# Biases and a residual put into PSUM by ScalarE in place of TensorE products, in a graph-network and LSTM kernel

## The chip, the cores and the metric

The kernel runs on one core of a Trainium2 chip. The metric is the device time of one execution in microseconds. The core's engines work in parallel, each through its own list of instructions in order: TensorE (PE; PEld is its weight load) multiplies into PSUM, VectorE (DVE) and ScalarE (ACT) read and write PSUM and SBUF, GpSimd (POOL) works on SBUF, and SyncE (SP) issues DMAs. Semaphores order them against each other.

## The reference, cut to what matters

The input x has 128 batches of 128 nodes with 128 features; adj is one 128x128 matrix.

```
y  = graph_net_0(x)                     # aggregate, linear, batchnorm, relu, linear, batchnorm
x1 = layernorm(x + y)
h  = relu(adj @ (x1 @ Wg0 + bg0))
h  = relu(adj @ (h  @ Wg1 + bg1))
for p in 1, 2, 3, 4:                    # windows of p time steps, an LSTM over each window
    last = lstm_last(Wih[p-1], Whh[p-1], bih[p-1], bhh[p-1], windows(h, p))
    h[last position of each window] = last
out = layernorm(x1 + h)
```

The kernel computes the first layer as (adj @ x1) @ Wg0 plus a bias term, and the second as adj @ (h @ Wg1 + bias).

## The kernel before

A first part (up to about 135 us) streams all of x through the first graph network with its two batch normalizations. The change touches only its end.

The second part handles the batches in eight groups of 16, four chunks (0 to 3) of four batches each; a chunk is a tile of 128x512. One **turn** of the loop works on three groups at once: thread y does the LSTMs of length 3 and 4 and the final normalization of the group before, thread x the two graph layers and the LSTMs of length 1 and 2 of the current group, and thread w the transposition and first normalization of the next. There is one first turn, six middle turns and one last turn, which does all LSTMs of the last group as well (its steps have a "+").

The order of the work is written out by hand as lists of steps, one list for each engine and kind of turn (PE_LOOP, ACT_LOOP, DVE_LOOP, POOL_LOOP and the same with FIRST and LAST). A step is a kind and a chunk, as lin1.0, or a kind and an LSTM unit: "gates.321.figo" are the gates f, i, g, o of length 3, step 2, half 1. The table AWAY says which steps are not done by VectorE ("a" ScalarE, "p" GpSimd).

The chain of one chunk j lies in one PSUM bank, `ps[:, j, :]`, from end to end:

- norm1 (TensorE) transposes the first network's output, made by yT on ScalarE; sum1 (VectorE) adds it to x; stats1, moments1, apply1 normalize it to x1.
- agg1 (TensorE) multiplies with adj. The result is split into a high and a low half-precision part: a copy "agg1" on ScalarE or VectorE, then Lagg1 on VectorE (line 1196, its operation recorded at 958).
- lin1 (TensorE, lines 752 to 756) puts in the bias by one product of 512 columns, and adds three more products. Copy "lin1" and Llin1 (line 1199) split it again.
- lin2 (lines 759 to 763) is one bias product of 512 columns and twelve of 128. Copy "lin2" and Llin2 split it. agg2 multiplies with adj once more; its parts are the input of the LSTMs.

A bank is free for norm1 of the next group once its reader is done: before, norm1 waits for Llin1 (semaphore rl_d) and lin2 waits for sum1 (y_d), so that the transposition stands between the two layers.

An LSTM unit has input products, hidden products (TensorE), gates and tanh (ScalarE, lines 870 and 883), the products c1 or fc and ig, cell and h (VectorE; some of c1 and fc on GpSimd, lines 1260 and 1265), and the high part hi (L1154, or ScalarE L910) and low part lo (L1158, or GpSimd L1271) of the hidden state. norm2 transposes the result, sum2, stats2, moments2 and apply2 (L1117 on VectorE, L904 on ScalarE) make the output. In the last group the residual x1 is put into PSUM by four products of full precision, "res2" (line 771), and norm2 adds to them.

All matmuls go through the helper at line 571. Records whose tiles are `ps<-bias_x,bias_w` are bias products, `ps<-z,wgh` those of lin1, `ps<-adj_t,z` agg1, and `ps<-z,cst` with 512 columns are the first group's inputs or res2.

## Time and profile before

| | |
|---|---|
| median of 3 runs | 761.74 us (761.59 to 763.02) |
| the profiled execution's own time | 761.58 us |
| its span, first to last instruction | 759.7 us |
| instructions | 15038 |
| busy: TensorE, VectorE, ScalarE, GpSimd | 734.0, 700.5, 648.8, 174.4 us |
| granted TensorE clock, mean | 0.996 of full |

Busy time is the union of an engine's records. TensorE's records overlap, since matmuls are pipelined: the time from the start of one to the start of the next tells what it costs. A wait is idle time of an engine, with the name of what ended it. Two execution times of this kernel can differ by a microsecond or so.

### The profile page before, as it was taken

How to read it: one execution, taken by the hardware profiler on the slowest of the kernel's cores; microseconds unless marked ns; L12 is line 12 of the kernel's file. 1: busy time of each engine (PE TensorE's matmuls, PEld its weight loads, DVE VectorE, ACT ScalarE, POOL GpSimd, SP SyncE). 2: the span in 40 equal slices, each digit the busy share in tenths (PEclk: the TensorE clock that was granted, in tenths of full speed). 3: DMA queues.
4: the chain of work that ended last, by engine and by line, in shares of the span. 5: the costliest groups of instructions: out<-in, count | busy, mean ns of one | idle time of the engine just before them, and what ended most of it. 6: DMA issues, size and time to landing. Idle time of an engine off the chain costs nothing.

```text
span 759.7 us, 15038 instructions
## 1 busy us (share of the span) xinstructions
PE 734.0 (97%) x5398; PEld 488.9 (64%) x5398; DVE 700.5 (92%) x1789; ACT 648.8 (85%) x1343; POOL 174.4 (23%) x167
## 2 busy tenths in 40 slices
PE   8999999999999999999999999999999999999995
PEld 6665444655686567656765686568656865656783
DVE  6999899798999999999999999999999999887798
ACT  6998998698789978996899789978997898798775
POOL 4553000203121402140214021403040304012014
PEclk9999999999999999999999999999999999999998
DMA  6551100101000120012001200120011001000002
GB/s 194 183 178 43 56 1 0 56 1 57 1 2 2 42 70 2 1 43 70 3 1 43 70 2 1 43 70 1 2 50 63 2 1 56 1 1 1 1 2 110
DMA packets 16921, 28.97 MB, mean 38 GB/s; under 512 B 2384, under 2 KB 3536, under 8 KB 16848
## 3 DMA queue, kind: packets, MB, share of 16 engines
q1 hardware_dynamic: 16848, 28.02, 11.3%
q8 instruction: 43, 0.70, 0.4%
q14 instruction: 30, 0.25, 0.1%
HBM read 19.62 MB, written 8.39 MB: 37 GB/s over the span
## 4 chain that ended last, share of the span: by engine, by line
PE 71%; DVE 20%; ACT 4%; POOL 3%; issue 2%; DVEq 0%; ACTq 0%; POOLq 0%
PE ps L571 69%; DVE z L1117 3%; DVE lst_y L1085 3%; POOL lmv_y L1255 3%; DVE z L1213 2%; PE ps L742 1%; DVE lmv_y L1110 1%; DVE gbuf_x L1149 1%; DVE z L1158 1%; ACT gbuf_x L870 1%; ACT z L870 1%; DVE z L958 1%; DVE z L1149 1%; ACT gbuf_y L870 1%; DVE z L1154 1%
## 5 line engine op out<-in xcount | busy, mean ns | idle before, releaser
L571 PE MATMUL ps<-z,W 128*128 128x256 f16 (+2 forms) x1872 | 310.3, 318 | 1.8 <-DVE z L1158 1.2
L571 PEld LDWEIGHTS ps<-z,W 128*128 128x128 f16 x1872 | 177.6, 98 | 104.7 <-DVE z L1158 3.3
L870 ACT ACTIVATE gbuf_y<-ps,gbias 128x256 f32<-128x256 f32 (+1 forms) x252 | 113.3, 497 | 13.0 <-PE ps L571 10.8
L870 ACT ACTIVATE gbuf_x<-ps,gbias 128x512 f32<-128x512 f32 (+2 forms) x194 | 120.2, 660 | 4.6 <-PE ps L571 4.3
L571 PE MATMUL ps<-hst_y,W 128*128 128x256 f16 (+1 forms) x840 | 115.0, 286 | 0.3 <-DVE hst_y L1158 0.3
L870 ACT ACTIVATE z<-ps,gbias 128x336 f32<-128x336 f32 (+2 forms) x178 | 90.7, 561 | 14.0 <-PE ps L571 13.4
L571 PEld LDWEIGHTS ps<-hst_y,W 128*128 128x128 f16 x840 | 81.3, 98 | 23.9 <-DVE hst_y L1158 1.4
L571 PE MATMUL ps<-hst_x,W 128*128 128x512 f16 (+2 forms) x312 | 60.9, 343 | 0.4 <-DVE hst_x L1158 0.2
L571 PE MATMUL ps<-z,hst_x 128*128 128x512 f32 x128 | 55.2, 593 | 0.8 <-ACT z L838 0.8
L571 PE MATMUL ps<-gbuf_y,hst_x 128*128 128x512 f16 x208 | 50.1, 379 | 0.9 <-DVE gbuf_y L958 0.9
L838 ACT ACTIVATE z<-z,bn 128x512 f32<-128x512 f32 x64 | 47.8, 798 | 2.8 <-DVE bn L999 2.8
L571 PEld LDWEIGHTS ps<-hst_x,W 128*128 128x128 f16 x312 | 30.1, 98 | 26.8 <-DVE hst_x L1158 1.6
L958 DVE SCALAR_TENSOR_TENSOR z<-ps,z 128x512 f16<-128x512 f32 x64 | 43.2, 683 | 3.7 <-ACT z L913 1.9
L571 PEld LDWEIGHTS ps<-z,hst_x 128*128 128x128 f32 x128 | 24.1, 190 | 31.6 <-issue 26.4
L1255 POOL TENSOR_TENSOR lmv_x<-lmv_x,minus_half 128x8 f32<-128x8 f32 (+1 forms) x18 | 29.5, 1640 | 62.5 <-DVE lmv_x L1103 62.5
L1149 DVE SCALAR_TENSOR_TENSOR gbuf_x<-gbuf_x 128x512 f32<-128x512 f32 (+2 forms) x57 | 37.0, 650 | 6.5 <-ACT gbuf_x L883 6.4
L1243 POOL TENSOR_TENSOR gbuf_y<-gbuf_y 128x512 f16<-128x512 f32 x32 | 37.0, 1158 | 24.8 <-ACT gbuf_y L803 24.8
L1255 POOL TENSOR_TENSOR lmv_y<-lmv_y,minus_half 128x8 f32<-128x8 f32 (+1 forms) x18 | 32.0, 1776 | 42.7 <-DVE lmv_y L1103 42.7
L975 DVE BATCH_NORM_STATS2 hst_y<-z 128x6 f32<-128x512 f32 x64 | 41.0, 680 | 0.3 <-ACT z L813 0.2
L883 ACT ACTIVATE gbuf_x<-cell_x 128x512 f32<-128x512 f32 (+2 forms) x57 | 34.4, 603 | 6.1 <-DVE cell_x L1142 6.1
L571 PE MATMUL ps<-bias_x,bias_w 128*128 128x512 f16 x85 | 29.2, 380 | 8.4 <-DVE z L958 8.4
L571 PEld LDWEIGHTS ps<-adj_t,z 128*128 128x128 f32 x256 | 30.2, 192 | 6.6 <-ACT gbuf_x L870 5.2
(171 smaller groups left out, 1410.9 us busy)
## 6 DMA issues: line engine op xcount, KB each, us to landing
gbuf_y<-in_xn_dram SPq DMA_DIRECT2D x32, 256.0 KB, 2.8
z<-in_xn_dram SPq DMA_DIRECT2D x32, 256.0 KB, 3.4
out_dram<-z SPq DMA_DIRECT2D x32, 256.0 KB, 2.0
gbuf_x<-in_WihT_dram SPq DMA_DIRECT2D x4, 256.0 KB, 3.1
gbuf_x<-in_WhhT_dram SPq DMA_DIRECT2D x4, 256.0 KB, 3.2
hst_x<-in_W1T_dram SPq DMA_DIRECT2D x1, 128.0 KB, 2.2
hst_x<-in_W2T_dram SPq DMA_DIRECT2D x1, 128.0 KB, 3.0
wg<-in_Wg_dram SPq DMA_DIRECT2D x2, 64.0 KB, 2.6
```

The costliest lines, as they stand in the source:

```text
L571: return pe.matmul(o, w, m, start=start, stop=stop, skip_group_check=True)
L838: a(z[:, h, cols(k)], z[:, h, cols(k)], ACT.Relu, bias=bn1[:, 3, h:h + 1], scale=bn1[:, 2, h:h + 1]).then_inc(r_act, 1)
L870: a(gate_buf(u, q), gate_bank(g, u, q), ACT.Tanh if q == "g" else ACT.Sigmoid, bias=gbias[:, at:at + 1], scale=scale).then_inc(g_a[t], 1)
L883: a(gate_buf(j, "i"), cell[t][:, j.c % 2, 0:j.n], ACT.Tanh).then_inc(tc_a[t], 1)
L958: return v.scalar_tensor_tensor(out=o, in0=full, scalar=scale, in1=high, op0=ALU.mult, op1=ALU.subtract)
L975: v.bn_stats(stats1[:, h, k, :], z[:, h, cols(k)]).then_inc(z_st, 1)
L1085: last = v.bn_stats(lst[t][:, j * CB + b, :], y[:, b * P:(b + 1) * P])
L1117: last = v.tensor_scalar(o[:, at], y[:, at], lmv[t][:, g % 2, 5, k:k + 1], lmv[t][:, g % 2, 6, k:k + 1], ALU.mult, ALU.add)
L1149: v.scalar_tensor_tensor(out=gate_buf(u, "g"), in0=gate_buf(u, "o"), scalar=HS, in1=gate_buf(u, "i"), op0=ALU.mult, op1=ALU.mult).then_inc ...
L1213: v.tensor_tensor(y, ps[:, bank0["y"] + j, :], y, ALU.add).then_inc(y2_d, 1)
L1243: gp.tensor_tensor(xp[:, k % 2, 1, :], x_ring[:, k % UNROLL, :], xp[:, k % 2, 0, :], ALU.subtract).then_inc(xl_p, 1)
L1255: gp.tensor_tensor(lmv[t][:, g % 2, 5, some], lmv[t][:, g % 2, 4, some], minus_half[:, 0:some.stop - some.start], ALU.pow).then_inc(rs_p[t ...
```

## The change

- The bias products of lin1 and lin2 are gone. At the start of the second part two small products make both bias tiles in PSUM bank 6, and ScalarE copies them to SBUF (`seed`). For each chunk ScalarE then copies the tile, four times side by side, into the chunk's bank: seed1 after Lagg1, seed2 after Llin1. lin1 and lin2 wait for these and add to them.
- The four residual products res2 of the last group are gone; ScalarE copies x1 into the bank (seed3).
- norm1 of the next group now waits for Llin2 (sl_d) and so follows the second layer; agg2, and no longer lin2, waits for sum1.
- A matmul's start flag is set for the first of a chunk's four agg1 products only, and likewise in norm2.
- All orders are new. In a middle turn ScalarE has agg1 of all chunks, lin1 of 0 and 2, lin2 of 1 to 3, and other hi steps; GpSimd has nine more steps of c1, fc and lo and two fewer (c1.310 and lo.321, now on VectorE). In the first turn VectorE has one more apply1, in the last one ScalarE one more apply2 (3+).

```diff
--- before.py
+++ after.py
 PE_FIRST = """
-    norm1.0- norm1.1- norm1.2- norm1.3- warm.9 warm.9 agg1.0 agg1.1 agg1.2 lin1.0 agg1.3 lin1.1 lin2.0 lin1.2
-    lin2.1 agg2.0 lin1.3 lin2.2 norm1.0 agg2.1 input.110 agg2.2 norm1.1 lin2.3 input.111 agg2.3 input.112 input.113
...
+    norm1.0- norm1.1- norm1.2- norm1.3- warm.9 warm.9 agg1.0 agg1.1 agg1.2 lin1.0 lin1.1 agg1.3 lin2.0 lin1.2
+    lin2.1 lin1.3 agg2.0 agg2.1 lin2.2 norm1.0 input.110 lin2.3 norm1.1 agg2.2 input.111 agg2.3 norm1.2 input.112
...
 PE_LOOP = """
-    agg1.0 agg1.1 agg1.2 input.310 agg1.3 input.311 input.320 lin1.0 lin1.1 hidden.320 lin1.2 norm1.0 input.321
-    hidden.321 lin2.0 norm1.1 input.330 hidden.330 norm1.2 lin2.1 input.331 lin1.3 hidden.331 norm1.3 lin2.2 agg2.0
-    input.410 lin2.3 input.411 agg2.1 input.420 agg2.2 hidden.420 agg2.3 input.421 hidden.421 input.110 input.430
-    hidden.430 input.111 input.431 hidden.431 input.112 input.113 input.440 hidden.440 input.210 input.441
-    hidden.441 input.211 norm2.0 norm2.1 input.220 hidden.220 norm2.2 norm2.3 input.221 hidden.221"""
+    agg1.0 agg1.1 agg1.2 input.310 agg1.3 input.311 input.320 lin1.0 lin1.1 hidden.320 input.321 hidden.321
+    input.330 lin1.2 lin2.0 hidden.330 lin2.1 norm1.0 lin1.3 input.331 hidden.331 norm1.1 input.410 lin2.2 lin2.3
+    agg2.0 agg2.1 input.411 input.420 norm1.2 hidden.420 agg2.2 norm1.3 input.421 hidden.421 agg2.3 input.430
+    hidden.430 input.110 input.111 input.431 hidden.431 input.112 input.440 input.113 hidden.440 input.210
+    input.441 hidden.441 input.211 norm2.0 norm2.1 input.220 hidden.220 norm2.2 norm2.3 input.221 hidden.221"""
 PE_LAST = """
...
-    hidden.440+ res2.0+ input.441+ hidden.441+ norm2.0+ res2.1+ norm2.1+ res2.2+ norm2.2+ res2.3+ norm2.3+"""
...
+    hidden.421+ norm2.2 input.430+ norm2.3 hidden.430+ input.431+ hidden.431+ input.440+ hidden.440+ input.441+
+    hidden.441+ norm2.0+ norm2.1+ norm2.2+ norm2.3+"""
 ACT_FIRST = """
-    yT.0- yT.2- yT.3- yT.0 yT.1 apply1.0- apply1.1- apply1.2- agg1.1 agg1.2 lin1.0 agg1.3 lin1.1 lin2.0 lin2.1
...
+    yT.0- yT.2- yT.3- yT.0 apply1.0- apply1.1- yT.1 agg1.0 agg1.1 seed1.0 agg1.2 seed1.1 lin1.0 seed1.2 seed2.0
+    agg1.3 seed2.1 seed1.3 lin1.2 lin2.1 seed2.2 agg2.0 agg2.1 lin2.2 seed2.3 yT.2 gates.110.igo lin2.3 tanh.110
...
 ACT_LOOP = """
-    gates.310.igo gates.311.igo agg1.1 agg1.2 tanh.310 agg1.3 yT.0 lin1.0 tanh.311 gates.320.fi lin1.1 gates.320.g
-    yT.1 gates.320.o tanh.320 yT.2 gates.321.fig lin2.0 gates.321.o gates.330.fi tanh.321 gates.330.go yT.3 lin2.1
...
+    gates.310.i agg1.0 gates.310.go agg1.1 gates.311.igo seed1.0 tanh.310 seed1.1 tanh.311 lin1.0 agg1.2
+    gates.320.figo seed2.0 yT.0 agg1.3 gates.321.figo tanh.320 seed1.2 seed1.3 tanh.321 lin1.2 seed2.1
+    gates.330.figo yT.1 lin2.1 tanh.330 seed2.2 yT.2 hi.330 gates.331.figo seed2.3 gates.410.i tanh.331 gates.410.g
+    lin2.2 hi.331 yT.3 gates.410.o tanh.410 gates.411.igo lin2.3 tanh.411 gates.420.figo agg2.0 tanh.420 agg2.1
+    gates.421.fig agg2.2 gates.421.o agg2.3 tanh.421 gates.430.figo gates.110.igo hi.421 gates.111.ig tanh.110
...
 ACT_LAST = """
...
-    gates.431+.figo gates.440+.fig tanh.431+ gates.440+.o hi.431+ tanh.440+ gates.441+.figo tanh.441+ apply2.0
-    apply2.1 apply2.0+ apply2.1+"""
...
+    gates.420+.o seed3.0+ tanh.420+ gates.421+.figo seed3.1+ hi.420+ tanh.421+ gates.430+.figo seed3.2+ tanh.430+
+    gates.431+.fig hi.430+ gates.431+.o tanh.431+ gates.440+.figo hi.431+ tanh.440+ hi.440+ gates.441+.figo
+    tanh.441+ seed3.3+ apply2.0 apply2.1 apply2.0+ apply2.1+ apply2.3+"""
 DVE_FIRST = """
...
-    moments1.3-.a moments1.3-.b moments1.3-.c agg1.0 moments1.3-.e Lagg1.0 apply1.3- Lagg1.1 Llin1.0 Lagg1.2
...
+    moments1.3-.b moments1.3-.c moments1.2-.e apply1.2- moments1.3-.e apply1.3- Lagg1.0 Lagg1.1 Lagg1.2 Llin1.0
...
 DVE_LOOP = """
-    agg1.0 Lagg1.0 Lagg1.1 h.310 hi.310 lo.310 Lagg1.2 h.311 Lagg1.3 Llin1.0 hi.311 ig.320 Llin1.1 cell.320 lo.311
-    sum1.0 stats1.0 h.320 lin1.2 ig.321 hi.320 lo.320 fc.321 Llin1.2 cell.321 sum1.1 fc.330 stats1.1 h.321 ig.330
-    cell.330 moments1.0.a hi.321 sum1.2 Llin2.0 h.330 hi.330 Llin1.3 moments1.0.b fc.331 ig.331 lo.330 cell.331
...
+    Lagg1.0 c1.310 Lagg1.1 h.310 hi.310 lo.310 h.311 Llin1.0 hi.311 ig.320 lin1.1 Lagg1.2 cell.320 Llin1.1 Lagg1.3
+    ig.321 h.320 cell.321 hi.320 lo.320 h.321 lin2.0 Llin1.2 Llin2.0 ig.330 hi.321 cell.330 sum1.0 Llin2.1 h.330
+    lo.321 lin1.3 Llin1.3 stats1.0 ig.331 cell.331 sum1.1 h.331 lo.331 Llin2.2 h.410 hi.410 lo.410 stats1.1
+    moments1.0.a h.411 sum1.2 Llin2.3 moments1.0.b ig.420 hi.411 cell.420 sum1.3 moments1.0.c agg2.0 h.420 hi.420
+    stats1.2 agg2.1 agg2.2 moments1.0.e ig.421 cell.421 apply1.0 agg2.3 ig.430 apply1.1 h.421 lo.421 c1.110
...
+    c1.210 h.440 fc.441 hi.440 ig.441 lo.440 h.210 moments1.1.e cell.441 sum2.0 sum2.1 h.441 stats2.0 lo.210 hi.441
+    stats2.1 moments2.0.a moments2.0.b moments2.0.c h.211 fc.220 ig.220 hi.211 moments2.0.e sum2.2 sum2.3 cell.220
+    stats2.2 stats2.3 h.220 moments2.1.a moments2.1.b fc.221 ig.221 moments2.1.c cell.221 lo.220 h.221 moments2.1.e
+    hi.221 lo.221 apply2.2 apply2.3"""
 DVE_LAST = """
...
-    moments2.0+.c moments2.1+.a apply2.2 moments2.1+.b stats2.2+ moments2.1+.c moments2.0+.e moments2.2+.a
-    stats2.3+ moments2.2+.b moments2.1+.e moments2.2+.c moments2.3+.a apply2.3 moments2.3+.b moments2.3+.c
-    moments2.2+.e apply2.2+ moments2.3+.e apply2.3+"""
...
+    moments2.2+.a moments2.2+.b moments2.0+.e moments2.2+.c stats2.3+ moments2.3+.a moments2.1+.e moments2.3+.b
+    moments2.2+.e moments2.3+.c apply2.3 moments2.3+.e apply2.2+"""
 POOL_LOOP = """
-    c1.310 c1.311 fc.320 lo.321 moments1.0.d fc.420 fc.421 lo.420 fc.430 moments1.1.d c1.211 lo.441 moments2.0.d
-    lo.211 moments2.1.d"""
+    c1.311 fc.320 lo.311 fc.321 fc.330 lo.330 fc.331 c1.410 c1.411 fc.420 lo.411 moments1.0.d lo.420 fc.421 fc.430
+    lo.110 moments1.1.d c1.211 lo.441 moments2.0.d lo.211 moments2.1.d"""
...
 AWAY = {
-    "c1": {"p": {"211", "310", "311"}},
-    "fc": {"p": {"320", "420", "421", "430", "430+", "431+"}},
-    "hi": {"a": {"112", "113", "210", "211", "220", "310+", "311+", "330+", "410", "411", "420", "420+", "421+", "430+", "431+"}},
-    "lo": {"p": {"211", "310+", "321", "420", "430+", "441", "441+"}},
+    "c1": {"p": {"211", "311", "410", "411"}},
+    "fc": {"p": {"320", "321", "330", "331", "420", "420+", "421", "421+", "430", "431+"}},
+    "hi": {"a": {"113", "210", "220", "321+", "330", "330+", "331", "410+", "411+", "420+", "421", "430", "430+", "431", "431+", "440+"}},
+    "lo": {"p": {"110", "211", "311", "320+", "321+", "330", "411", "411+", "420", "420+", "421+", "441", "441+"}},
     "x1h": {},
     "x1l": {},
-    "agg1": {"a": {1, 2, 3}},
-    "lin1": {"a": {0, 1, 3}},
-    "lin2": {"a": {0, 1, 2, 3}},
-    "apply1": {"a": {"0-", "1-", 2, "2-", 3}},
-    "apply2": {"a": {0, "0+", 1, "1+"}},
+    "agg1": {"a": {0, 1, 2, 3}},
+    "lin1": {"a": {0, 2}},
+    "lin2": {"a": {1, 2, 3}},
+    "apply1": {"a": {"0-", "1-", 2, 3}},
+    "apply2": {"a": {0, "0+", 1, "1+", "3+"}},
...
-        bias2_x = sb("bias2_x", [P, CB, P], F16)
+        bias2_x = sb("bias2_x", [P, P], F16)
+        seed = sb("seed", [P, 2, P])
...
+            mm(ps[:, 6, 0:P], bias1_w[:], bias1_x[:, 0, :], True, True)
+            mm(ps[:, 6, P:2 * P], bias2_w[:], bias2_x[:], True, True).then_inc(seed_t, 1)
+
+            def node_products(o, stat, mov, j):
 
                 for b in range(CB):
...
-                            pe.wait_ge(rl_d, chunk_no(g - 1, j))
+                            pe.wait_ge(sl_d, chunk_no(g - 1, j))
...
                     elif kind == "lin1":
 
-                        pe.wait_ge(vl_d, chunk_no(g, j))
-                        mm(o, bias1_w[:], bias1_x[:, :, :].rearrange("p b c -> p (b c)"), True, False)
+                        pe.wait_ge(seed1_a, chunk_no(g, j))
                         mm(o, wgh[:, 0, 0, :], opB[:, j, 0, :], False, False)
                         mm(o, wgh[:, 0, 1, :], opB[:, j, 0, :], False, False)
                         mm(o, wgh[:, 0, 0, :], opB[:, j, 1, :], False, True).then_inc(lin1_t, 1)
                     elif kind == "lin2":
 
-                        pe.wait_ge(rl_d, chunk_no(g, j))
+                        pe.wait_ge(seed2_a, chunk_no(g, j))
+                        paired_products(o, opA[:, j, :, :], wgh[:, 1, :, :], False).then_inc(lin2_t, 1)
+                    elif kind == "agg2":
+
+                        pe.wait_ge(sl_d, chunk_no(g, j))
                         if gw is not None and gw > 1:
                             pe.wait_ge(y_d, chunk_no(gw - 1, j))
-                        mm(o, bias2_w[:], bias2_x[:, :, :].rearrange("p b c -> p (b c)"), True, False)
-                        paired_products(o, opA[:, j, :, :], wgh[:, 1, :, :], False).then_inc(lin2_t, 1)
-                    elif kind == "agg2":
-
-                        pe.wait_ge(sl_d, chunk_no(g, j))
                         paired_products(o, opB[:, j, :, :], adjh, True).then_inc(agg2_t, 1)
-                    elif kind == "res2":
-
-                        pe.wait_ge(y2_d, g * GCH + j + 1)
-                        mm(ps[:, bank0["y"] + j, :], ident, x1[:, g % 3, cols(j)], True, False)
                     elif kind == "norm2":
 
                         o = ps[:, bank0["y"] + j, :]
                         t = "x" if late(g) else "y"
                         pe.wait_ge(*done("lo", lo_s, g, unit(4, 4, j // 2, t)))
-                        if not late(g):
+                        if late(g):
+                            pe.wait_ge(seed3_a, j + 1)
+                        else:
                             pe.wait_ge(g_a[t], gate_count(g, unit(4, 4, 1, t), BANK_GATE[j]))
                         for b in range(CB):
                             r, k = divmod(j * CB + b, BI)
                             of = [by_time(H[:, g % 2, part, :])[:, r, :, k] for part in range(2)]
-                            mm(o[:, b * P:(b + 1) * P], of[0], idh[:], not late(g), False)
+                            mm(o[:, b * P:(b + 1) * P], of[0], idh[:], b == 0 and not late(g), False)
...
+            act.wait_ge(seed_t, 1)
+            a(seed[:, :, :], ps[:, 6, 0:2 * P].rearrange("p (l c) -> p l c", l=2), ACT.Copy).then_inc(pre_a, 1)
+            act.wait_ge(pre_a, 5)
             act.wait_ge(bn2_d, BN_STEPS)
+
+            def put_bias(j, layer):
+                return a(ps[:, j, :].rearrange("p (b c) -> p b c", b=CB),
+                         seed[:, layer, :].unsqueeze(1).to_broadcast([P, CB, P]), ACT.Copy)
...
+                    elif kind == "seed1":
+                        act.wait_ge(vl_d, chunk_no(g, j))
+                        put_bias(j, 0).then_inc(seed1_a, 1)
+                    elif kind == "seed3":
+                        act.wait_ge(*apply_done("apply1", x1_s, g, j))
+                        act.wait_ge(y2_d, g * GCH + j + 1)
+                        a(ps[:, bank0["y"] + j, :], x1[:, g % 3, cols(j)], ACT.Copy).then_inc(seed3_a, 1)
+                    elif kind == "seed2":
+                        act.wait_ge(rl_d, chunk_no(g, j))
+                        put_bias(j, 1).then_inc(seed2_a, 1)
...
-                    bias_operand(2, tmp[:, 1, :], bias2_x, 4, 5, CB)
+                    bias_operand(2, tmp[:, 1, :], bias2_x, 4, 5, 1)
```

## Rows read from the trace of the kernel before

**Rows 1.** The page, parts 1 and 4: busy share; the chain that ended last

```profile
PE 734.0 (97%) x5398; PEld 488.9 (64%) x5398; DVE 700.5 (92%) x1789; ACT 648.8 (85%) x1343; POOL 174.4 (23%) x167
...
PE 71%; DVE 20%; ACT 4%; POOL 3%; issue 2%; DVEq 0%; ACTq 0%; POOLq 0%
```

**Rows 2.** Windows, two middle turns: us, busy us (instructions) of each engine, clock, DMA

```profile
332.90:408.80 75.90, 73.96 (x574) 51.45 (x574) 72.85 (x192) 65.58 (x143) 17.15 (x15) 1.00 0.08 29
560.20:635.80 75.60, 73.79 (x574) 51.49 (x574) 72.84 (x192) 65.46 (x143) 17.14 (x15) 1.00 0.08 29
```

**Rows 3.** Timeline of TensorE at lin1.0 and lin1.1: start us, us, what, [idle before]

```profile
342.66 0.39 PE L571 MATMUL ps<-bias_x,bias_w 128*128 128x512 f16 x1 [1.40 <-DVE z L958]
...
343.53 0.38 PE L571 MATMUL ps<-bias_x,bias_w 128*128 128x512 f16 x1
```

**Rows 4.** Waits in one middle turn: us in total, times, longest us

```profile
PE ps L571 <- DVE z L958: 1.4, 1, 1.4
PEld ps L571 <- ACT gbuf_x L870: 1.1, 2, 0.9
```

**Rows 5.** Groups of ScalarE by shape, whole span: xcount | busy us, mean ns

```profile
L870 ACT ACTIVATE gbuf_y<-ps,gbias 128x256 f32<-128x256 f32 x154 | 66.4, 473 | 2.1 <-PE ps L571 0.5
...
L883 ACT ACTIVATE gbuf_x<-cell_x 128x512 f32<-128x512 f32 x48 | 30.3, 632 | 4.8 <-DVE cell_x L1142 4.8
...
L887 ACT ACTIVATE yT<-z,bn 128x512 f32<-128x512 f32 x31 | 25.4, 821 | 7.4 <-DVE bn L999 5.6 <-PE ps L571 1.6
...
L913 ACT ACTIVATE z<-ps 128x512 f16<-128x512 f32 x24 | 13.7, 603 | 1.7 <-PE ps L571 1.7
```

**Rows 6.** Timeline of VectorE at the end of turn 2

```profile
337.93 3.35 DVE L1117 TENSOR_SCALAR z<-z,lmv_y 128x128 f32<-128x128 f32 x8
...
341.91 0.69 DVE L958 SCALAR_TENSOR_TENSOR z<-ps,z 128x512 f16<-128x512 f32 x1
```

**Rows 7.** Line L1117 in one middle turn: duration ns min/median/max, first and last start

```profile
L1117 DVE TENSOR_SCALAR z<-z,lmv_y x8: 334/338/957, 337.9 to 340.9; 128x128 f32<-128x128 f32 x8
L1117 DVE TENSOR_SCALAR z<-z,lmv_x x8: 336/340/348, 367.8 to 377.4; 128x128 f32<-128x128 f32 x8
```

**Rows 8.** Timeline of GpSimd in the stretch of rows 6

```profile
338.39 0.90 POOL L1260 TENSOR_TENSOR cell_y<-gbuf_y 128x336 f32<-128x336 f32 x1 [1.64 <-ACT gbuf_y L870]
339.78 0.90 POOL L1260 TENSOR_TENSOR cell_y<-gbuf_y 128x336 f32<-128x336 f32 x1 [0.49 <-ACT gbuf_y L870]
```

**Rows 9.** Groups of GpSimd by shape in one middle turn

```profile
L1260 POOL TENSOR_TENSOR cell_y<-gbuf_y 128x336 f32<-128x336 f32 x2 | 1.8, 898 | 2.1 <-ACT gbuf_y L870 2.1
...
L1271 POOL TENSOR_TENSOR hst_x<-z,hst_x 128x512 f16<-128x512 f32 x1 | 1.1, 1147 | 0.0
```

**Rows 10.** Timeline of all engines where the first normalization starts

```profile
134.81 0.27 DVE L999 TENSOR_SCALAR bn<-bn,mv,v 128x1 f32<-128x1 f32 x1
...
134.91 1.04 PE L571 MATMUL ps<-z,cst 128*128 128x512 f32 x2
...
135.12 0.81 ACT L887 ACTIVATE yT<-z,bn 128x512 f32<-128x512 f32 x1 [5.60 <-DVE bn L999]
...
135.99 0.38 PE L571 MATMUL ps<-cst,yT 128*128 128x128 f32 x1
```

**Rows 11.** Timeline of the first group's chain, VectorE and TensorE

```profile
146.25 1.36 DVE L1117 TENSOR_SCALAR z<-ps,lmv_x 128x128 f32<-128x128 f32 x4
...
146.51 0.38 PE L571 MATMUL ps<-bias_x,bias_w 128*128 128x512 f16 x1
```

**Rows 12.** Timeline of TensorE near the end

```profile
741.27 1.02 PE L571 MATMUL ps<-z,cst 128*128 128x512 f32 x2
742.13 1.47 PE L571 MATMUL ps<-z,W 128*128 128x256 f16 x12
```

**Rows 13.** Timeline of the last applies, ScalarE and VectorE

```profile
751.46 2.90 ACT L904 ACTIVATE z<-ps,lmv_y 128x128 f32<-128x128 f32 x8 [1.39 <-DVE lmv_y L1110]
...
755.83 1.36 DVE L1117 TENSOR_SCALAR z<-ps,lmv_y 128x128 f32<-128x128 f32 x4
```

132 lines of the change are left out of this document (60 added, 72 removed).

## The prediction

> **What bounds the kernel now.** I read the page first: TensorE is busy 97% of the span and makes 71% of the chain that ended last, VectorE 20% [rows 1]. A busy share on TensorE proves little, because matmuls overlap, so I looked at what its instructions do between two waits. A middle turn, from one agg1.0 to the next, takes 75.6 to 75.9 us; in one of 75.9 TensorE is busy 73.96, VectorE 72.85, ScalarE 65.58 and GpSimd 17.15 us [rows 2], and all six look alike. Then the timeline: lin1.0 starts at 342.66 and lin1.1 at 343.53, with four 512-column products between, so 0.87/4 = 0.217 us each; one record lasts 0.38 to 0.39 us, but the next product starts after 0.217 [rows 3]. TensorE issues without pause wherever it doesn't wait. So a product of 512 columns that is removed is worth 0.217 us there, not 0.38, and not nothing.
>
> What is left are waits. The list of waits of that turn has two that matter: 1.4 us for a VectorE result (the low half Lagg1.0, needed by lin1.0) and 1.1 us in two pieces for ScalarE's last gates before agg1 [rows 4]. TensorE sets the pace; VectorE, with 72.85 of 75.9 us, runs close behind and decides these waits.
>
> **Bias products, middle turns.** A turn has four for lin1 and four for lin2: 8 x 0.217 = 1.73 us off TensorE, which stands in line behind the same wait as the products after it (the wait is in front of the bias product), so nothing hides it. Six turns: 10.4 us.
>
> **Seeds on ScalarE.** Eight copies of 128x512 a turn, SBUF to PSUM. No row shows ScalarE writing PSUM. The nearest rows are its plain copy out of PSUM, 0.603 us, its tanh from SBUF to SBUF, 0.632, and its yT with scale and bias operands, 0.821 [rows 5]. I take 0.60, the plain copy, and keep 0.60 to 0.82. ScalarE also takes agg1.0 and gives up one copy each of lin1 and lin2 (net one copy less, 0.6); its high-half copies stay eight. So ScalarE goes from 65.6 to 65.6 + 4.8 - 0.6 = 69.8 us a turn, 71.5 at the dear end: still under TensorE's 73.96 - 1.73 = 72.2. ScalarE: Activation LUTs, in its step-by-step section, says of the Trainium skill that a ScalarE write to PSUM is faster than one to SBUF; no row of this kernel shows one, and by it the seeds would lie at or under the cheap end.
>
> **The wait at lin1.0.** In queue order ahead of it: VectorE finishes apply2.2 and apply2.3 (337.93, 3.35 us), copies agg1.0 out, then makes Lagg1.0 at 341.91 and lin1.0 starts at 342.66 [rows 6, 3]. The change puts agg1.0 on ScalarE (0.7 us sooner for Lagg1.0) and adds a seed between Lagg1.0 and lin1.0 (0.6 us and a hand-over later): about even. But among those eight apply instructions the longest took 0.957 us where the median is 0.338, while none of the first normalization's took more than 0.348 [rows 7]; GpSimd's two c1 products, 0.90 us each, lie inside the same 3.35 us [rows 6, 8]. I read that as two apply instructions held, one by each product, for 0.957 - 0.338 = 0.6 us. After the change c1.310 is on VectorE, behind Lagg1.0, and c1.311 comes after gates that ScalarE reaches later. Up to 1.2 us of hold go. Against it stand ScalarE's new steps ahead of seed1.0 (six gates, two copies). Behind a waiting seed1.0 stand tanh.310, seed1.1 and tanh.311, and the hidden product of step 320 waits for those. I take 0.3 us a turn off this wait, bounds 1.4 us less (all of it gone) and 1.1 us more (hand-over, seed and 0.4 us of lateness on later seeds).
>
> **Work moved off VectorE.** A turn's VectorE order loses 16 steps and gains 10: 192 instructions become 186, at the mean of 72.85/192 = 0.38 us that is 2.3 us less. GpSimd's products of gates and low halves go from 11 to 18 a turn, at 0.90 to 1.15 us [rows 9] some 6.3 to 8 us more: 25 of 75 us, no bound by itself. GpSimd can hold VectorE, as above; that is the third rival. Taken in the forecast at zero net: relief of 2.3 us against new holds.
>
> **norm1 behind lin2, agg2 behind sum1.** Transpositions now wait for Llin2 and agg2 for sum1. In the new order four to eight other products stand between each such pair; following the chains through the new queues with the lengths of the rows, I find each operand ready 0.1 to 0.4 us ahead of its product. Cost zero, with 0.1 us per thin place if cover is lost.
>
> The middle turns thus fall by 1.73 + 0.3 = 2.0 us, 12.0 in all. Bounds 0.6 and 3.1 us a turn (the two bounds of the wait, held to 1.1 less and more).
>
> **The start.** ScalarE now waits for two seed products behind the last of the first inputs, copies them out, and waits for that copy, before its first yT. Today the last first input starts at 134.91, the normalization's scale and bias are ready at 134.81 + 0.27 = 135.08, yT.0 starts at 135.12 and its transposition at 135.99 [rows 10]. A 512-column product in full precision holds TensorE 0.86 us (worked out under the last turn), so the two short seed products follow at 135.77 and end about 0.3 later; ScalarE's 256-column read of PSUM takes 0.473 [rows 5]; yT.0 starts near 136.6. That is 1.45 us later, and yT.0 leads to the statistics, so everything behind moves: +1.45 (1.2 to 1.8). In the first group's chain VectorE now does apply1.2 and apply1.3 (1.36 us each, the second from 146.25 today [rows 11]) ahead of Lagg1.0, then lin1.0 needs its seed: the second would start near 145.0, Lagg1.0 end 2.0 us later and the seed at 147.6, against a lin1.0 at 146.51 today. Seven bias products that no longer stand before input.110 give back 7 x 0.11, half their length, as the chain binds there at least as much as TensorE. Say +0.35, in all +1.8 (1.0 to 2.6).
>
> **The last turn.** 8 x 0.217 = 1.7 us of bias products. Of the four residual products, two passes each, res2.0 stands ahead of the last LSTM products: the next product starts 742.13 - 741.27 = 0.86 us after it [rows 12]. The others stand between the last normalizations, where the end is VectorE's: 2.6 us in all. Now the tail: today VectorE's apply2.3+ ends last, at 755.83 + 1.36 = 757.19, while ScalarE's two end at 754.36 [rows 13]. Afterwards ScalarE takes apply2.3+ as a third, 1.45 us (2.90/2) more, so its end would be 755.8 on today's clock, 1.3 us before 757.19; VectorE, rid of it, ends no later. Together -3.9 (-3.0 if VectorE's statistics keep the end, -5.0 if apply2.3+ leaves whole, 2.6 + 1.36 and 1.0 for VectorE's other lost steps).
>
> **Sum.** +1.8 - 12.0 - 3.9 = -14.1. The profiled execution took 761.58 us (span 759.7 and 1.9 around it), 0.16 under the median of 761.74. 761.6 - 14.1 = **747.5 us**.
>
> **Rivals.** *ScalarE's queue comes late.* Each seed is one more hand-over between VectorE and TensorE, in a queue that is filled to 69.8 of about 74 us. If the wait at lin1.0 grows by the seed, 0.6, instead of shrinking by 0.3, a turn gains only 1.73 - 0.6 = 1.1: 6.7 + 3.9 - 1.8 = 8.8, so 752.8 us. For it: the seeds wait for VectorE in a strict queue, with gates behind them. Against: ScalarE idles 10 us a turn now. Chance 0.20.
>
> *The products were cover.* If TensorE waits for the same VectorE results at the same moments, each removed product only lengthens the next wait; turns stay at 75.7, the last turn's 1.7 is lost too: 761.6 + 1.8 - 2.2 = 761.2 us. For it: VectorE's 72.85 us a turn. Against: 2.5 us of waits against 74 us of issue, and VectorE's load falls. Chance 0.06.
>
> *Slower: GpSimd holds VectorE.* The mechanism is in the trace: apply2 instructions that start with a GpSimd product end with it [rows 6, 7]. VectorE without the six instructions and the two old holds has 72.85 - 2.3 - 1.2 = 69.4 us; seven more products (nine moved in, two out), each holding it h, make 69.4 + 7h. Start and tail bring -2.1 us, 0.35 a turn, so slower overall begins at 76.05, h = 0.95 us: every one must hold VectorE for its whole length. At the 1.147 us of the longest product the turn is 77.4, and 6 x 1.7 - 2.1 gives 769.7 us. Against: the two products beside apply2 cost 0.6 us each, and if all seven did, 69.4 + 4.2 = 73.6 us would still be a gain. Chance 0.07. Perfetto Trace Analysis in the Trainium skill, under Optimizing Scalar/DVE Operations, says that GpSimd and VectorE share a read port, so that moving work between them might not help; the two held apply2 instructions agree. By it the move alone would give VectorE nothing, 71.6 us a turn, and at most the 0.3 us from the wait would be lost, 749.3 us.
>
> **Chances and range.** The forecast (742 to 751) has 0.62, a better one (both waits vanish) 0.05, the rivals 0.20, 0.06 and 0.07. 0.2% of 761.7 is 1.5 us, about what a measurement can tell from no change. Faster: 0.62 + 0.05 + 0.20 = 0.87; same 0.06; slower 0.07. The range goes from three microseconds gained a turn (761.6 - 18.6 - 3 + 1.8 = 741.8) to 0.6 gained a turn with the dear start and the small tail (761.6 - 3.6 - 3.0 + 2.6 = 757.6): 741.5 to 758.
>
> **What would show it.** Turns of about 73.7 us from one agg1 to the next, with TensorE busy near 72; seeds of 0.60 us on ScalarE; a yT.0 that starts 1.4 us later than today; VectorE under 71 us a turn; agg1 to lin1.0 waits of about 1.1 us; a last store some 4 us closer to the last agg1. The forecast is wrong if seeds take over 0.8 us, if TensorE shows new waits on ScalarE's seeds in the middle of a turn, or if VectorE records stretch beside GpSimd's new products.

## The result, and the profile after

The changed kernel takes 739.87 us (median of 4 runs, 739.25 to 740.97), the one before 762.37 beside it; the ratio is 0.9707, 95% interval 0.969 to 0.9724. The forecast was 747.5 us and its range began at 741.5: the direction was right, the gain more than half as large again as forecast, and outside the range. The profiled execution took 739.25 us, its span is 737.5. Of all executions reported below one, of the kernel with one added wait on GpSimd, took 1981 us and is left out; every other lies within 0.2% of its kernel's median.

From the start of a turn's agg1.0 to that of the next, in TensorE's timelines:

| stretch | before | after | measured | forecast |
|---|---|---|---|---|
| start to the first agg1.0 | 143.83 | 145.13 | +1.3 | +1.45 |
| first turn | 39.27 | 39.36 | +0.1 | +0.35 |
| six middle turns | 452.7 | 433.4 | -19.3 | -12.0 |
| last turn to the end | 123.9 | 119.6 | -4.3 | -3.9 |
| span | 759.7 | 737.5 | -22.2 | -14.1 |

Seven of the eight missing microseconds are in the middle turns. The page of the kernel after, busy time and the chain that ended last:

```profile
PE 716.3 (97%) x5328; PEld 478.3 (65%) x5328; DVE 671.2 (91%) x1741; ACT 675.6 (92%) x1403; POOL 228.5 (31%) x221
...
PE 57%; DVE 24%; ACT 12%; issue 3%; POOL 2%; DMA 0%; POOLq 0%; SPq 0%; ACTq 0%; DVEq 0%
```

Windows over the same two middle turns as [rows 2] (length, then busy time of TensorE, its weight loads, VectorE, ScalarE and GpSimd):

```profile
328.60:400.90 72.30, 72.08 (x567) 50.01 (x567) 68.23 (x186) 68.64 (x150) 24.30 (x22) 1.00 0.09 30
545.60:617.90 72.30, 72.08 (x568) 50.00 (x567) 68.23 (x187) 68.67 (x150) 24.28 (x22) 1.00 0.09 31
```

VectorE fell by 4.6 us, from 72.85, where the forecast had 2.3 for the moved steps and used none of it; TensorE by 1.9. The time in which TensorE idles fell too, from 1.94 to 0.22 us (75.90 less 73.96, 72.30 less 72.08), so a turn gained about as much from waits as from TensorE's work. At the seam of the turn, the timeline that answers to [rows 3, 6, 8]:

```profile
333.35 2.14 DVE L1134 TENSOR_SCALAR z<-z,lmv_y 128x128 f32<-128x128 f32 x8
...
335.40 0.69 DVE L975 SCALAR_TENSOR_TENSOR z<-ps,z 128x512 f16<-128x512 f32 x1
...
336.06 1.20 POOL L1277 TENSOR_TENSOR cell_y<-gbuf_y 128x336 f32<-128x336 f32 x1 [3.89 <-ACT gbuf_y L877]
...
336.27 0.63 ACT L865 ACTIVATE ps<-seed 128x512 f32<-128x512 f32 x1
...
336.96 0.33 PEld L572 LDWEIGHTS ps<-z,wgh 128*128 128x128 f16 x3 [0.23 <-ACT ps L865]
336.96 1.28 PE L572 MATMUL ps<-z,wgh 128*128 128x512 f16 x4
...
337.85 0.11 PEld L572 LDWEIGHTS ps<-z,wgh 128*128 128x128 f16 x2 [0.56 <-ACT ps L865]
```

The weight load of lin1.0 before:

```profile
342.65 0.10 PEld L571 LDWEIGHTS ps<-bias_x,bias_w 128*128 128x128 f16 x1 [1.74 <-DVE z L958]
```

The last applies take 2.14 us in place of 3.35 [rows 6]: each of the eight is 340 to 345 ns, none 957 [rows 7], because GpSimd's product now begins at 336.06, when VectorE is past them. Lagg1.0 starts 2.05 us behind the first apply, not 3.98; the seed follows it at once; and the product of lin1.0 at 336.96 shows no wait, where it had 1.4 us [rows 4]. Its weight load waits 0.23 us, not 1.74, and what ends that wait is now the seed; at lin1.1 (337.85) it is 0.56 us, for a seed again. The two largest waits of TensorE's weight loads that are left in that turn come from ScalarE, the second from seeds (us in total, times, longest):

```profile
PEld ps L572 <- ACT gbuf_y L877: 1.2, 5, 0.5
PEld ps L572 <- ACT ps L865: 1.0, 3, 0.6
```

ScalarE's groups by shape (count, busy us, mean ns): seeds, the tanh from SBUF to SBUF, the copy out of PSUM, the copy from SBUF to SBUF.

```profile
L865 ACT ACTIVATE ps<-seed 128x512 f32<-128x512 f32 x64 | 38.5, 613 | 1.1 <-DVE z L1216 1.0
L890 ACT ACTIVATE gbuf_x<-cell_x 128x512 f32<-128x512 f32 x48 | 31.0, 645 | 4.5 <-DVE cell_x L1159 4.0 <-DVE cell_x L1143 0.5
...
L920 ACT ACTIVATE z<-ps 128x512 f16<-128x512 f32 x32 | 19.1, 598 | 0.4 <-PE ps L572 0.3
...
L917 ACT ACTIVATE z<-gbuf_x 128x512 f16<-128x512 f32 x16 | 10.0, 626 | 0.3 <-DVE gbuf_x L1166 0.3
```

A seed is 0.613 us, close to the forecast's 0.60. Where the first normalization starts (against [rows 10]), the seed products follow the last first input by 0.88 us, the copy takes 0.38, and yT.0 starts at 136.43, 1.31 later than before. Counted from the start of the last first input, which itself comes at 134.73 to 136.10 in the 20 traces of this document, yT.0 starts 1.61 behind it in place of 0.21, so 1.40 later:

```profile
134.82 1.04 PE L572 MATMUL ps<-z,cst 128*128 128x512 f32 x2
...
135.70 0.28 PE L572 MATMUL ps<-bias_x,bias_w 128*128 128x128 f16 x2
...
136.01 0.38 ACT L860 ACTIVATE seed<-ps 128x256 f32<-128x256 f32 x1 [6.58 <-PE ps L572]
136.43 0.81 ACT L894 ACTIVATE yT<-z,bn 128x512 f32<-128x512 f32 x1
```

And at the end (against [rows 13]) ScalarE's three applies end at 734.00, VectorE's last at 733.74:

```profile
729.51 4.49 ACT L911 ACTIVATE z<-ps,lmv_y 128x128 f32<-128x128 f32 x12 [0.58 <-DVE lmv_y L1127]
...
732.38 1.36 DVE L1134 TENSOR_SCALAR z<-ps,lmv_y 128x128 f32<-128x128 f32 x4
```

### The profile page after: what moved, and what is told of

Read it like the earlier page. It is cut to its first block, busy times and chain, and to the rows that moved or that the text cites. A ratio compares the mean times of both kernels' runs of the same rounds, so it can differ in the third digit from the quotient of the medians.

```text
span 737.5 us, 14973 instructions
## 1 busy us (share of the span) xinstructions
PE 716.3 (97%) x5328; PEld 478.3 (65%) x5328; DVE 671.2 (91%) x1741; ACT 675.6 (92%) x1403; POOL 228.5 (31%) x221
## 4 chain that ended last, share of the span: by engine, by line
PE 57%; DVE 24%; ACT 12%; issue 3%; POOL 2%; DMA 0%; POOLq 0%; SPq 0%; ACTq 0%; DVEq 0%
PE ps L572 56%; DVE lst_y L1102 3%; ACT gbuf_y L877 2%; DVE z L1230 2%; ACT z L877 2%; DVE z L1175 2%; POOL lmv_y L1272 2%; DVE gbuf_x L1166 2%; PE ps L746 1%; DVE cell_x L1159 1%; ACT z L911 1%; DVE cell_x L1143 1%; ACT gbuf_x L890 1%; ACT gbuf_x L877 1%; DVE cell_y L1159 1%
## 5 line engine op out<-in xcount | busy, mean ns | idle before, releaser
L877 ACT ACTIVATE z<-ps,gbias 128x336 f32<-128x336 f32 (+2 forms) x178 | 87.6, 563 | 7.2 <-PE ps L572 6.8
L1166 DVE SCALAR_TENSOR_TENSOR gbuf_y<-gbuf_y 128x256 f32<-128x256 f32 (+1 forms) x70 | 35.0, 500 | 9.2 <-ACT gbuf_y L890 8.6
L1282 POOL TENSOR_TENSOR gbuf_y<-gbuf_y,cell_y 128x336 f32<-128x336 f32 (+1 forms) x28 | 23.1, 825 | 53.6 <-ACT gbuf_y L877 53.6
```

Source lines behind the costliest of these rows:

```text
L877: a(gate_buf(u, q), gate_bank(g, u, q), ACT.Tanh if q == "g" else ACT.Sigmoid, bias=gbias[:, at:at + 1], scale=scale).then_inc(g_a[t], 1)
L1166: v.scalar_tensor_tensor(out=gate_buf(u, "g"), in0=gate_buf(u, "o"), scalar=HS, in1=gate_buf(u, "i"), op0=ALU.mult, op1=ALU.mult).then_inc ...
L1282: gp.tensor_tensor(gate_buf(u, "f"), gate_buf(u, "f"), cell[t][:, u.c % 2, 0:u.n], ALU.mult).then_inc(fc_s[t]["p"], 1)
```

## The experiments

Below, "a turn" is the mean of the six middle turns of the profiled run: 75.45 us before, 72.23 after. A **held** instruction is a VectorE record that took at least 60 ns more than the lower quartile of its line and shape in that run. A middle turn (the fourth agg1.0 to the fifth) has five of them before, 2.81 us too long in all, and one after, 0.46. Their sums come from the records of the trace. In the diffs, "..." stands for the parts of an edit that are left out: changes of the lists that follow from it, declarations, or the same edit at the second layer.

**The orders without the seeds.** The changed kernel, with products in place of the seeds of both layers:

```diff
-                        pe.wait_ge(seed1_a, chunk_no(g, j))
+                        pe.wait_ge(vl_d, chunk_no(g, j))
+                        mm(o, bias1_w[:], bias1_x[:, :, :].rearrange("p b c -> p (b c)"), True, False)
...
```

> The changed kernel's orders, with both biases put in by products again (64 products of 512 columns) and no seed1 or seed2 on ScalarE; seed3 and the making of the bias tiles stay. Theory: of the 3.4 us that a middle turn lost, 1.73 are the eight products and the rest are two waits at the seam of two turns that the new orders shorten, whoever puts in the bias. Then the products cost 64 x 0.217 = 13.9 us, less about 0.5 us a turn in which TensorE waits for seeds now: 748 to 754 us, turns of 73.3 to 74.1 us, and no wait over 0.6 us at lin1.0. Rival: the seam's waits are short because ScalarE puts in the bias ahead of TensorE; then they come back and the turn is near 75.7 us, 758 to 763 us.

Measured: 748.22 us, ratio 0.9817 (0.9803 to 0.9832), 73.44 us a turn. This is what the theory said. The orders alone, with the moves between engines that belong to them, bring 2.0 us a turn, the exchange of products for seeds 1.2.

**No bias at all, in the new orders.** As above, without the product:

```diff
-                        pe.wait_ge(seed1_a, chunk_no(g, j))
-                        mm(o, wgh[:, 0, 0, :], opB[:, j, 0, :], False, False)
+                        pe.wait_ge(vl_d, chunk_no(g, j))
+                        mm(o, wgh[:, 0, 0, :], opB[:, j, 0, :], True, False)
...
```

> The changed kernel without the eight seeds of a turn and with no products in their place; the output lacks both layers' bias. It shows what the seeds cost where they are. Theory (the changed orders with products were 1.1 us a turn slower, not 1.74, so the seeds give back 0.5 to 0.6 us a turn in waits): turns of 71.5 to 71.9 us, 735 to 738 us. Rival (the seeds cost nothing in these orders): turns of 72.1 to 72.4 us, 739 to 741 us.

Measured: 737.1 us, ratio 0.9665 (0.9649 to 0.9681), 71.95 us a turn. So in the new orders the products are worth 1.50 us of their 1.74, and the seeds give back 0.29. The theory had twice that.

**No bias at all, in the old orders.** In the kernel before:

```diff
-                        mm(o, bias1_w[:], bias1_x[:, :, :].rearrange("p b c -> p (b c)"), True, False)
-                        mm(o, wgh[:, 0, 0, :], opB[:, j, 0, :], False, False)
+                        mm(o, wgh[:, 0, 0, :], opB[:, j, 0, :], True, False)
...
```

> The kernel before, in its own orders, without the bias products of both layers and with nothing in their place: the output lacks both layers' bias. It shows what the 1.74 us of products a turn are worth there. Theory (VectorE sets the pace of the old turn): turns of 75.0 to 75.7 us, 757 to 761 us. Rival, the prediction's own step (TensorE sets it): turns of 74.0 us and 1.7 us off the last, 749 to 752 us.

Measured: 756.84 us, ratio 0.9931 (0.9916 to 0.9946), 74.79 us a turn. Only 0.66 of the 1.74 us a turn are gained, a little more than the theory allowed and far from the rival's 1.7; the rest turns into waits. Its window and its longest wait of TensorE:

```profile
332.30:407.45 75.15, 72.82 (x567) 50.37 (x567) 72.72 (x192) 65.60 (x143) 17.14 (x15) 1.00 0.09 29
```

```profile
PE ps L571 <- DVE z L956: 1.4, 1, 1.4
```

TensorE is busy 1.1 us less than in [rows 2], the turn is 0.75 shorter, and the wait for Lagg1.0 stands as it stood in [rows 4].

**Seeds in the old orders.** The kernel before with seed1 and seed2 entered in its ScalarE lists, seed2 waiting for sum1 of the next group:

```diff
-    gates.310.igo gates.311.igo agg1.1 agg1.2 tanh.310 agg1.3 yT.0 lin1.0 tanh.311 gates.320.fi lin1.1 gates.320.g
+    gates.310.igo gates.311.igo agg1.1 seed1.0 agg1.2 seed1.1 tanh.310 agg1.3 yT.0 seed1.2 lin1.0 tanh.311
...
```

> The kernel before, in its own orders, with the bias products of both layers replaced by seeds; the transposition stays between the layers, so what its start flags leave of the second layer's bias in a bank is not the reference's. Theory (a seed is one more hand-over, and the seeds' net gain of 1.1 us a turn that the changed orders with products showed holds here too): turns of 74.5 to 74.9 us, 754 to 757 us. Rival 1 (the whole price of the products, 1.74 us, is gained): turns of 74.0 us, 751 us. Rival 2 (the products were cover for VectorE's results, which bind in the old orders): turns of 75.5 us or more, 761 us or more.

Measured: 796.8 us, ratio 1.045 (1.0432 to 1.0467), 78.99 us a turn: only the bound of rival 2 holds it, and not for its reason. The wait list of a middle turn:

```profile
PEld ps L574 <- ACT ps L867: 4.0, 4, 2.4
PE ps L574 <- ACT ps L867: 2.7, 4, 2.0
```

TensorE waits for seeds that stand in ScalarE's list behind work that isn't ready. Another placing might do better; these lists have no room for the seeds where I put them.

**Work put back on VectorE.** The changed kernel with the nine steps that had gone to GpSimd (lo.311, 330, 411, 110, fc.321, 330, 331, c1.410, 411) back on VectorE, in every kind of turn that has them:

```diff
-    "c1": {"p": {"211", "311", "410", "411"}},
+    "c1": {"p": {"211", "311"}},
...
-    c1.311 fc.320 lo.311 fc.321 fc.330 lo.330 fc.331 c1.410 c1.411 fc.420 lo.411 moments1.0.d lo.420 fc.421 fc.430
-    lo.110 moments1.1.d c1.211 lo.441 moments2.0.d lo.211 moments2.1.d"""
+    c1.311 fc.320 fc.420 moments1.0.d lo.420 fc.421 fc.430 moments1.1.d c1.211 lo.441 moments2.0.d lo.211
+    moments2.1.d"""
```

> The changed kernel with the nine steps of c1, fc and lo that it had moved from VectorE to GpSimd back on VectorE; everything else as changed. VectorE then has 68.2 + 9 x 0.38 = 71.7 us of work a turn. Theory (the waits at the seam went because VectorE had less to do): most of the 1.65 us of waits a turn come back, turns of 73.5 to 74.3 us, 748 to 752 us in all. Rival (they went because of what stands in the queues right at the seam, and the nine steps lie in the middle of the turn): turns of 72.3 to 72.7 us, 740 to 742 us.

Measured: 764.5 us, ratio 1.0027 (1.0016 to 1.0038), 75.57 us a turn: 3.3 us more, over the theory's range and more than all the orders had brought. Holds have little part in it: one held record, 0.58 us.

**Load without meaning on VectorE.** Nine extra products at the same places of the middle turns, read by nobody:

```diff
+                    elif kind == "pad":
+                        dve.wait_ge(pad_s, (g - 1) * 9 + j)
+                        v.tensor_tensor(pad[:], pad_in[:], pad_in[:], ALU.mult).then_inc(pad_s, 1)
...
```

> The changed kernel with nine extra products of 128x256 on VectorE in each middle turn, at the places where the nine moved steps had been, read from a constant tile and written to a tile that nobody reads: 9 x 0.42 = 3.8 us of pure load. Theory (VectorE's queue is as much a bound as TensorE's): turns of 75.3 to 76.1 us, 758 to 763 us. Rival (putting the nine steps back cost time because they stood in the chain of the LSTM, and load by itself fits into the 4 us a turn that VectorE is idle): turns of 72.4 to 74.0 us, 740 to 750 us.

Measured: 761.6 us, ratio 0.9994 (0.9985 to 1.0004), 75.72 us a turn. Windows of both kernels, the one with the nine steps first:

```profile
336.95:412.59 75.64, 73.04 (x568) 49.61 (x566) 71.80 (x196) 68.76 (x150) 16.02 (x13) 1.00 0.09 29
```

```profile
335.69:411.45 75.76, 73.22 (x568) 49.75 (x567) 73.02 (x196) 68.60 (x150) 24.65 (x22) 1.00 0.09 29
```

TensorE has eight products a turn less than before the change in both, and the turn is as long as before. VectorE at 72 to 73 us makes a turn of 75.6 to 75.9 here as in [rows 2], with the bias products or without; only the old orders without products do a little better, 75.15 at 72.72. It is the load and not the LSTM's chain, since the extra products feed nothing. But a part of that load is holds: six held records, 3.06 us, where the changed kernel has 0.46. So this run doesn't price a microsecond of VectorE's own work; the run before it, with hardly a hold, shows that the nine steps alone are enough.

**One copy at the seam.** The changed kernel with agg1.0's copy on VectorE:

```diff
-    "agg1": {"a": {0, 1, 2, 3}},
+    "agg1": {"a": {1, 2, 3}},
...
```

> The changed kernel with the first copy of the aggregation, agg1.0, back on VectorE behind apply2.3, as before the change. Theory (load alone counts): 0.7 us more on VectorE and as much less on ScalarE change a turn by no more than 0.3 us, 740 to 742 us. Rival (the copy stands in the chain from the last applies to lin1.0, so lin1.0 starts that much later): 0.7 us a turn, turns of 73.0 us, 744 to 746 us.

Measured: 744.34 us, ratio 0.9766 (0.9752 to 0.9781), 72.71 us a turn: 0.48 us for 0.68 us of work, between the theory and the rival.

**The two holds, with a load in exchange.** The kernel before with c1.310 and c1.311 on VectorE and moments2.0.e ahead of cell.220.

```diff
-    "c1": {"p": {"211", "310", "311"}},
+    "c1": {"p": {"211"}},
...
```

> The kernel before with two small moves in its orders and nothing else: c1.310 and c1.311 go from GpSimd to VectorE, behind Lagg1.0 and Lagg1.1, and moments2.0.e goes ahead of cell.220 on VectorE. Theory: three VectorE instructions a turn were held by GpSimd products (two applies by 0.6 us each, moments2.0.e by 0.95), and these holds make the seam's waits. They go, VectorE gets 0.84 us more work: a turn of 74.2 to 74.8 us, 754 to 757 us in all. Rival, the waits fell with VectorE's load: VectorE has more work here, so the turn stays at 75.7 or grows by up to 0.8: 762 to 768 us.

Measured: 762.11 us, ratio 1.0001 (0.9991 to 1.0011), 75.50 us a turn. By itself this spoke against holds as the cause. The trace shows why it didn't decide: moments2.0.e was held as before (1.115 us), and in place of 1.21 us of holds VectorE had got 0.96 us of products.

**The two holds, with nothing in exchange.** The kernel before; GpSimd's first product waits until VectorE's applies are done:

```diff
                         u, t = j, j.thread
+                        if (u.p, u.s, u.c, t) == (3, 1, 0, "y") and 0 < g < GROUPS - 1:
+                            pool.wait_ge(*apply_done("apply2", o_s, g - 1, 3))
                         pool.wait_ge(g_a[t], gate_count(g, u, "g"))
```

> The kernel before with one edit: GpSimd's product c1.310 waits until VectorE's apply2.3 is done, so that c1.310 and c1.311 run beside VectorE's reads of PSUM (agg1.0, Lagg1.0, Lagg1.1) and no longer beside the two apply2 instructions that they held by 1.2 us. No step changes its engine or its place. Theory (VectorE's queue sets the pace of the old turn, steps and holds alike): turns of 74.6 to 75.0 us, 754 to 757 us. Rival (the hold is in the shadow of other waits, or tanh.310 gets late): turns of 75.5 us or more, 760 us or more.

Measured: 755.56 us, ratio 0.9913 (0.9897 to 0.993), 74.47 us a turn. One added wait on GpSimd makes the old kernel 0.9% faster. Timeline at the seam:

```profile
337.60 2.13 DVE L1117 TENSOR_SCALAR z<-z,lmv_y 128x128 f32<-128x128 f32 x8
...
339.81 1.75 POOL L1262 TENSOR_TENSOR cell_y<-gbuf_y 128x336 f32<-128x336 f32 x2 [3.39 <-ACT gbuf_y L870]
...
341.11 0.39 PE L571 MATMUL ps<-bias_x,bias_w 128*128 128x512 f16 x1 [0.19 <-DVE z L958]
```

The products now run beside agg1.0 and Lagg1, which read PSUM; the applies take 2.13 us as in the changed kernel, and lin1.0 waits 0.19 us, not 1.4. The turn gained 0.98 of the 1.21 us of these holds.

**A third hold.** The same, with moments2.0.e behind sum2.3 in VectorE's list (`cell.220 sum2.2 sum2.3 moments2.0.e`). Before, that tiny instruction lay inside GpSimd's lo.211:

```profile
404.26 1.15 POOL L1271 TENSOR_TENSOR hst_x<-z,hst_x 128x512 f16<-128x512 f32 x1
404.33 1.11 DVE L1110 TENSOR_TENSOR lmv_y<-lmv_y 128x8 f32<-128x8 f32 x1
405.36 1.27 DVE L1213 TENSOR_TENSOR z<-ps,z 128x512 f32<-128x512 f32 x2
```

> The same, and moments2.0.e, which GpSimd's lo.211 holds by 0.95 us, stands behind VectorE's sum2.3, so that lo.211 runs beside two reads of PSUM. Theory: 2.1 us of holds less a turn in all, turns of 73.5 to 74.2 us (TensorE's own issue is 72.95), 748 to 752 us. Rival: no better than the kernel with the later c1 alone.

Measured: 753.14 us, ratio 0.9881 (0.9864 to 0.9897), 74.28 us a turn, 0.66 us of holds left. The third hold was worth 0.2 us a turn, less than expected: ScalarE's apply2.0 waits for that step, still idles for it (0.64 us, 0.54 before) and starts 3.36 us ahead of the next agg1.0, as before (3.37). That distance doesn't move, which points to ScalarE's chain from there as what decides that end of the turn; no run tests it.

**Without holds and without bias.** The kernel without the third hold, with the edit of the one without bias in the old orders.

> The kernel before without the holds and also without the bias products of both layers; the output lacks both layers' bias. In the old orders the products were worth 0.8 us a turn of their 1.74, and the holds 1.5. Theory (two queues of nearly the same length: what is taken from one counts in full only when the other is short as well): the products are now worth 1.1 to 1.7 us a turn, turns of 72.6 to 73.3 us, 741 to 746 us. Rival (the two gains simply add): 0.8 us a turn, turns of 73.5 us or more, 747 us or more.

Measured: 747.72 us, ratio 0.9805 (0.979 to 0.982), 73.62 us a turn, 0.66 less than with the products. The rival was right: in the old orders holds (1.17) and products (0.66) simply add.

**More products on GpSimd.** The changed kernel with nine extra 128x256 products on GpSimd:

```diff
+    c1.311 pad.0 fc.320 lo.311 pad.1 fc.321 fc.330 pad.2 lo.330 fc.331 pad.3 c1.410 c1.411 pad.4 fc.420 lo.411
...
```

> The changed kernel with nine extra products of 128x256 on GpSimd in each middle turn, results unused: some 9 x 0.9 = 8 us of load on an engine that works 24 of 72 us. Theory (GpSimd has room and holds VectorE only in part, 0 to 0.15 us a product): turns of 72.3 to 73.6 us, 740 to 748 us. Rival (each product holds VectorE by 0.6 us as the two beside the old applies did): 5 us a turn, 765 us or more.

Measured: 754.24 us, ratio 0.9898 (0.9883 to 0.9912), 74.65 us a turn, between theory and rival. VectorE's busy time rose by 2.8 us though it had no more to do (nine held records, 3.8 us). Two places in its timeline: a product of 0.51 us and a low part of 0.41 begin just after a GpSimd product has begun, and take 0.90 and 0.92.

```profile
360.28 0.62 POOL L1281 TENSOR_TENSOR pad<-pad_in 128x256 f16<-128x256 f32 x1
360.35 0.90 DVE L1157 TENSOR_TENSOR z<-z 128x336 f32<-128x336 f32 x1
...
365.72 0.73 POOL L1285 TENSOR_TENSOR cell_y<-gbuf_y 128x256 f32<-128x256 f32 x1 [2.20 <-ACT gbuf_y L881]
365.80 0.92 DVE L1179 TENSOR_TENSOR hst_y<-gbuf_y,hst_y 128x256 f16<-128x256 f32 x1
```

**The same, placed.** Eight such products, each let go by the VectorE step after which VectorE reads PSUM or takes statistics:

```diff
+    c1.311 fc.320 lo.311 fc.321 pad.0 fc.330 pad.1 lo.330 fc.331 pad.2 c1.410 pad.3 c1.411 pad.4 fc.420 lo.411
...
```

> The changed kernel with eight extra GpSimd products of 128x256 in each middle turn, as in the run with nine, but each waits for the VectorE step after which VectorE reads PSUM or takes its statistics. Theory (a GpSimd product holds only those VectorE instructions that begin inside it and work on SBUF operands alone; it can be placed so that it holds none): turns of 72.3 to 72.8 us, 740 to 743 us. Rival (extra GpSimd products cost 0.27 us a turn each, wherever they stand): turns of 74.2 us or more, 751 us or more.

Measured: 741.0 us, ratio 0.9725 (0.971 to 0.9739), 72.39 us a turn: 0.02 us a product, where the unplaced ones cost 0.27.

**The nine steps to GpSimd in the old orders.** The kernel before with the nine steps moved, in the same sequence:

```diff
-    c1.310 c1.311 fc.320 lo.321 moments1.0.d fc.420 fc.421 lo.420 fc.430 moments1.1.d c1.211 lo.441 moments2.0.d
+    c1.310 c1.311 fc.320 lo.311 fc.321 fc.330 lo.321 fc.331 lo.330 c1.410 c1.411 moments1.0.d fc.420 lo.411
+    fc.421 lo.420 fc.430 lo.110 moments1.1.d c1.211 lo.441 moments2.0.d lo.211 moments2.1.d
...
```

> The kernel before, in its own orders and with its bias products, with only the same nine steps moved from VectorE to GpSimd. VectorE falls from 72.9 to about 69.5 us a turn, GpSimd rises to about 25. Theory (VectorE's load makes the waits): 1.0 to 1.6 us of waits a turn go, turns of 74.2 to 74.9 us, 753 to 757 us. Rival (GpSimd's products hold VectorE, or, at three times the length, are late for those who need them, so that the move alone gives nothing): turns of 75.5 us or more, 760 us or more.

Measured: 786.49 us, ratio 1.032 (1.0304 to 1.0335), 79.28 us a turn. VectorE is 2.2 us less busy and the turn 3.8 us longer. GpSimd takes its list in order: the power step of the normalization now stands behind two c1 products, VectorE idles 1.53 us for it, the hidden state behind it is late, and TensorE waits 1.8 us at that one place. At a second power step, behind lo.110, VectorE idles 2.8 us. The holds grew as well, from 2.81 us a turn to 3.9 or 4.7. So both parts of the rival came, and the run doesn't say what each cost:

```profile
377.37 0.17 DVE L1111 TENSOR_TENSOR lmv_x<-lmv_x 128x8 f32<-128x8 f32 x1 [1.53 <-POOL lmv_x L1256]
...
379.15 1.05 PE L572 MATMUL ps<-hst_y,W 128*128 128x256 f16 x8 [1.81 <-DVE hst_y L1159]
```

VectorE's waits for power steps in that turn (us in total, times, longest):

```profile
DVE lmv_x L1111 <- POOL lmv_x L1256: 4.3, 2, 2.8
```

**Load on ScalarE.** Nine extra copies of 128x256, spread evenly over its list of the middle turn:

```diff
+                    elif kind == "pad":
+                        a(pad[:], pad_in[:], ACT.Copy)
...
```

> The changed kernel with nine extra copies of 128x256 on ScalarE in each middle turn, spread evenly over its list, results unused: about 9 x 0.4 = 3.6 us of load on an engine that is idle 3.7 us of a turn. Theory (ScalarE is now the third engine without slack): a turn grows by 1.0 to 3.0 us, 746 to 758 us. Rival (ScalarE has slack, the seeds could have cost more): under 0.5 us a turn, 740 to 743 us.

Measured: 751.32 us, ratio 0.9857 (0.9842 to 0.9871), 73.96 us a turn, as the theory had it: nine copies of 0.40 to 0.58 us lengthen the turn by 1.7 us. ScalarE, at 68.6 us, takes up a part of steps put anywhere, not all.

**Load on TensorE.** The changed kernel with a product of zeros, 512 columns, before each lin1 and lin2:

```diff
+                        mm(o, zw[:], bias1_x[:, :, :].rearrange("p b c -> p (b c)"), False, False)
...
```

> The changed kernel with one more product in front of every lin1 and lin2, 512 columns wide, of a stationary tile of zeros: it adds nothing to the result. Theory: TensorE issues without pause, so each costs 0.217 us: 64 x 0.217 = 13.9, so 753.8 us, and turns of 74.0 us. Rival, the products were cover: a part of them falls into waits that are there anyway, of which a turn now has 1.0 us; under +7 us in all, below 747 us.

Measured: 750.66 us, ratio 0.9844 (0.983 to 0.9859), 73.55 us a turn: 1.31 of 1.74 us. The theory's 753.8 was 3 us too high.

**Start.** The changed kernel with the two seed products behind the first of the first inputs:

```diff
             first_inputs(0)
+            mm(ps[:, 6, 0:P], bias1_w[:], bias1_x[:, 0, :], True, True)
+            mm(ps[:, 6, P:2 * P], bias2_w[:], bias2_x[:], True, True).then_inc(seed_t, 1)
...
```

> The changed kernel with the two products that make the bias tiles placed behind the first of the first inputs, not the last, so that ScalarE copies them while it would idle. Theory: the copy made the first yT 1.3 us late and nothing behind hid it; 1.2 to 1.4 us faster than the changed kernel, 738.6 us, first agg1 at 143.8 us in place of 145.1. Rival: a later wait takes it back, 739.9 us.

Measured: 739.04 us, ratio 0.9696 (0.9681 to 0.971). It beats the kernel before and is the fastest version with a full output, but its 0.8 us under the changed kernel are inside both intervals. In its profile yT.0 starts 0.11 us behind the last first input's start, not 1.61; but that input itself came 1.16 us later than in the changed kernel's profile (135.98, not 134.82), which hides most of the gain.

**The residual.** The changed kernel with the four products res2 back in place of seed3:

```diff
+                    elif kind == "res2":
+                        pe.wait_ge(y2_d, g * GCH + j + 1)
+                        mm(ps[:, bank0["y"] + j, :], ident, x1[:, g % 3, cols(j)], True, False)
...
```

> The changed kernel with the last group's residual put in by the four full-precision products res2 as before, without the four seed3 copies. The prediction's term for these products was 2.6 us. Theory (one product of 0.86 us stands ahead of the last LSTM products, the others between the last normalizations, where VectorE and ScalarE set the end): 0.9 to 2.6 us more, 740.8 to 742.5 us. Rival (the end is set elsewhere and the residual products are hidden): 739.5 to 740.3 us.

Measured: 741.01 us, ratio 0.9724 (0.9708 to 0.974); the last turn is 119.88 us, 0.3 longer; the medians differ by 1.1 us, with intervals that overlap. In the new orders the products were mostly hidden; the 2.6 us of the forecast were not there. In the old orders no run took them out alone.

## Why the prediction was wrong

**What bounds the kernel: the step behind the others that failed.** The forecast let TensorE set the pace, with VectorE "close behind", because TensorE issues without pause wherever it doesn't wait. Both queues set it together, and ScalarE's is not far off. Load on VectorE brought a turn of 72.2 back to 75.7 although TensorE's products stayed away; 1.74 us less on TensorE in the old orders were worth 0.66. (The 2.5 us of waits in the prediction add 1.4 of TensorE and 1.1 of its weight loads; TensorE itself idles 1.94 in that turn [rows 2].)

**Work moved off VectorE: taken at zero net, while the orders that it belongs to are the largest part.** This is the term that failed. The steps are 2.4 us a turn shorter by sums of usual durations (forecast 2.3), and the holds fell by another 2.35. The forecast had both sizes nearly in hand, 2.3 and 1.2, and booked 0.3 for them. The orders, with the products still in, bring 12.1 us over the middle turns, where the forecast had 1.8 for them (0.3 a turn). The two holds at the seam account for 5.9 us of what can be shown alone in the old orders, all three for 7.0. How the other 5 divide between the moved steps and the new sequence isn't separated: the nine steps moved into the old lists made them slower, and put back in the new ones they took everything away.

**The wait at lin1.0.** Named rightly, with its cause, and mis-sized: 0.3 us a turn was taken, 1.4 (the lower bound) came. The forecast let the seed take the place of what agg1.0's copy on ScalarE saves. The seed does end lin1.0's wait now, but with the hold gone too it comes so early that 0.23 us of wait are left, and 0.56 at lin1.1. With this, one of the prediction's signs of being wrong came in part: waits for seeds, 1.0 us a turn at weight loads, worth 0.29 of the turn.

**Bias products.** Forecast 10.4 us over six turns; 9.0 in the new orders and 4.0 in the old. The seeds cost 1.7 back. Net 7.3, so this term alone was 3 us too large, and the orders' 10 us too small; the two errors partly cancel, and that the total is only 7.6 us off is in part luck.

**Seeds.** 0.613 us, near the 0.60 taken. ScalarE's busy time is 65.3 us a turn without the eight seeds and 68.6 with them, so they add 3.3 us and not 4.8: its records overlap (the seed from 336.27 lasts until 336.90, and ScalarE's next record begins at 336.79). ScalarE: Activation LUTs in the Trainium skill says in its step-by-step section that ScalarE writes PSUM faster than SBUF. The rows go the same way, 613 ns for the copy into PSUM against 626 for the copy from SBUF to SBUF of the same shape; but the second also converts to half precision, so they don't isolate the target.

**norm1 behind lin2, start, first group.** No wait of the turn names them; +1.3 and +0.1 us against +1.45 and +0.35. Since the first part differs by more than a microsecond from run to run, the better figure for the start is yT.0's own delay, +1.40.

**The last turn.** -4.3 against -3.9, for other reasons than forecast: exchanging the residual gives 0.3 in the new orders and not 2.6. In the old orders the missing bias gives 1.2 there, and the holds taken out of the middle turns 1.6; the new orders with products give 3.1 in all. That the sum came out near is luck.

**The rivals.** *ScalarE late*: real in the old lists (3.5 us a turn lost), 0.29 us in the new. *Products were cover*: true for 1.08 of the 1.74 us in the old orders, for 0.24 in the new. *GpSimd holds VectorE*: the mechanism is the right one, with the sign reversed. Seven more products a turn came with four holds fewer, since the count of products doesn't decide.

## What to carry to other kernels

When two engines are both busy within 5% of a turn, a saving on one is worth what the other's queue leaves of it: price a microsecond on each by padding it with work that nobody reads, before summing. Look for instructions of an engine that take two or three times their usual time, see what runs beside them on the other, and move that, not the instruction: here one added wait on GpSimd was worth 0.9%. A seed, or a step sent to another engine, is worth its saving only where it stands in that engine's list at a time when its operand is ready; the same edits lost 3% and 4.5% in lists that weren't made for them.

## What the runs showed of the hardware

What a GpSimd product does to VectorE depends on what VectorE starts inside it. Over the middle turns of all 20 traces, between 180 and 620 us: of 14740 VectorE records with no GpSimd instruction beside them, none was held; of 1682 that ran already when a product of c1, fc, lo (or an extra one) began, none; of 1129 that began inside one and read PSUM, none; of 1539 statistics, none. Of 1040 others, which work on SBUF alone, 363 were held, by up to 0.96 us; of the 677 that weren't, 659 began in the last 0.2 us of the product and 18 within 0.08 us of its own beginning. A held instruction lasts until the product's end or up to 0.55 us longer. GpSimd's other kind of work holds nothing: of 1119 records on SBUF alone that began inside a power step of the normalization (4 or 8 columns, 1.0 to 2.1 us) with more than 0.2 us of it left, none was held.

SBUF — State Buffer in the Trainium skill says under Who interferes with whom that a VectorE instruction with two SBUF inputs, or in a two-port mode, and a GpSimd instruction that reads SBUF lock each other out, and that the one issued first keeps the port for its whole length; with at most one SBUF input and outside these modes there is no contention. The counts beside products agree in every class. The power steps don't fit: they read SBUF too, and VectorE's records beside them were not held, so here the measurement decides. The more general sentence that the prediction drew on, from Perfetto Trace Analysis in the Trainium skill, under Optimizing Scalar/DVE Operations, is that moving work between the two might not help. This case's runs show both sides of it: an extra GpSimd product cost 0.02 us when placed and 0.27 when not.
